# Experts stage of a gated cross-attention and mixture-of-experts block: destination rows computed on VectorE in two operations

## What was changed

VectorE takes over the destination rows, in `take_dest`, between `take_weights` and `y`: one operation compares the first column with the step's expert (read from the table `step_f` instead of an extra column of the bias row) and multiplies, and a second adds the token column and writes the integer `dest` itself. GpSimd's three small operations and their waits are gone; it waits for `dest` and `y` and issues the scatters. `take_meta`, on VectorE, now waits for VectorE's own `dest` instead of GpSimd's `destf`; ScalarE's copy of the bias row no longer waits for GpSimd; the wait for the scatters of two steps before (`sent`) moves ahead of the second operation of `take_dest`.

```diff
--- before.py
+++ after.py
@@ -881,7 +881,7 @@
         w2 = sb("w2", [P, E, FC, D])
         gate_c = sb("gate_c", [P, FC, E])
         b1g_c = sb("b1g_c", [P, FC, E])
-        b2_row = sb("b2_row", [P, E, D + 1])
+        b2_row = sb("b2_row", [P, E, D])
 
         pad_rows = sb("pad_rows", [P, E + 1, 2, ROW])
         tf = sb("tf", [P, 4, E])
@@ -895,7 +895,7 @@
 
         rows = sb("rows", [P, 2, 2, ROW])
         meta = sb("meta", [P, 2, 2, 2])
-        b2_now = sb("b2_now", [P, 2, D + 1])
+        b2_now = sb("b2_now", [P, 2, D])
         destf = sb("destf", [P, 2, 2])
         dest = sb("dest", [P, 2, 2, 1], I32)
         rT = sb("rT", [P, 2, 2, SL])
@@ -913,7 +913,7 @@
         rows_in = [sem(f"rows_in{i}") for i in range(2)]
         meta_read, turned, rT_ready = (sem(n) for n in ("meta_read", "rows_turned", "rT_ready"))
         h_done, gelued, y_done, y_ready = (sem(n) for n in ("h_done", "gelued", "y_done", "y_ready"))
-        destf_step, dest_ready, w1_ready, b2_ready = (sem(n) for n in ("destf_step", "dest_ready", "w1_ready", "b2_ready"))
+        destf_ready, dest_ready, w1_ready, b2_ready = (sem(n) for n in ("destf_ready", "dest_ready", "w1_ready", "b2_ready"))
         w_split, sw1_split, xs_split = sem("w_split"), sem("sw1_split"), sem("xs_split")
         sent = [sem(f"sent{i}") for i in range(2)]
         biased = sem("biased")
@@ -1092,7 +1092,6 @@
                     if c == 2:
                         if not isinstance(t, int) or t >= 2:
                             ac.wait_ge(y_ready, t - 1)
-                            wait_apart(ac, destf_step, t * 2 - 2)
                         ac.activation(b2_now[:, par, :], b2_row[:, bass.ds(e, 1), :].rearrange("p a d -> p (a d)"),
                                       ACT.Copy).then_inc(b2_ready, 1)
                     if c % 2 == 0:
@@ -1176,7 +1175,6 @@
                 split_tokens(q + 2, q % 2)
                 keep(q, q % 2)
             ve.wait_ge(biases_in, 48)
-            ve.tensor_copy(b2_row[:, :, D], cst[:, C_EXP:C_EXP + E])
             ve.tensor_tensor(b1g_c[:, :, :], b1g_c[:, :, :], gate_c[:, :, :], ALU.mult).then_inc(biases_ready, 1)
             first = max(4, NQ - 2 - E)
             for q in range(4, first):
@@ -1199,7 +1197,7 @@
             def take_meta(t, par, i):
                 ve.wait_ge(rows_in[par], i * 16 + 16)
                 if not isinstance(t, int) or t >= 2:
-                    ve.wait_ge(destf_step, (t - 1) * 2)
+                    ve.wait_ge(dest_ready, t - 1)
                 ve.tensor_copy(meta[:, par], rows[:, par, :, D:ROW]).then_inc(meta_read, 1)
 
             def take_rows(t, par):
@@ -1216,6 +1214,16 @@
                 ve.tensor_copy(w1_now[:, par, :, :].rearrange("p i f -> p (i f)").bitcast(F32R),
                                w1[:, bass.ds(e, 1), :, :].rearrange("p a i f -> p (a i f)").bitcast(F32R))\
                   .then_inc(w1_ready, 1)
+
+            def take_dest(t, par, i):
+
+                wait_apart(ve, meta_read, t + 1)
+                ve.tensor_scalar(destf[:, par], meta[:, par, :, 0], step_f[:, 0, bass.ds(t, 1)], -float(TOK),
+                                 ALU.is_equal, ALU.mult).then_inc(destf_ready, 1)
+                if not isinstance(i, int) or i >= 1:
+                    ve.wait_ge(sent[par], i * 32)
+                wait_apart(ve, destf_ready, t + 1)
+                ve.tensor_tensor(dest[:, par, :, 0], destf[:, par], meta[:, par, :, 1], ALU.add).then_inc(dest_ready, 1)
 
             ve.wait_ge(table_ready, 1)
             take_weights(0, 0)
@@ -1230,9 +1238,8 @@
             def body(t, par, i):
                 take_rows(t + 2, par)
                 take_weights(t + 3, 1 - par)
+                take_dest(t, par, i)
                 ve.wait_ge(b2_ready, t + 1)
-                if not isinstance(i, int) or i >= 1:
-                    ve.wait_ge(sent[par], i * 32)
                 ve.wait_ge(y_done, t + 1)
                 ve.tensor_tensor(y[:, par], y_ps[par][:, 0:2 * D].rearrange("p (h d) -> p h d", d=D),
                                  b2_now[:, par, 0:D].unsqueeze(1).broadcast_to([P, 2, D]), ALU.add).then_inc(y_ready, 1)
@@ -1263,23 +1270,7 @@
                 add_bias(q)
             po.wait_ge(table_ready, 1)
 
-            def place(t, par):
-
-                po.wait_ge(meta_read, t + 1)
-                if not isinstance(t, int) or t >= 2:
-                    po.wait_ge(dest_ready, t - 1)
-                wait_apart(po, b2_ready, t + 1)
-                po.tensor_scalar(destf[:, par], meta[:, par, :, 0], b2_now[:, par, D:D + 1], -float(TOK),
-                                 ALU.is_equal, ALU.mult).then_inc(destf_step, 1)
-                po.wait_ge(destf_step, t * 2 + 1)
-                po.tensor_tensor(destf[:, par], destf[:, par], meta[:, par, :, 1], ALU.add).then_inc(destf_step, 1)
-
             def body(t, par, i):
-                place(t, par)
-                if not isinstance(i, int) or i >= 1:
-                    po.wait_ge(sent[par], i * 32)
-                wait_apart(po, destf_step, t * 2 + 2)
-                po.tensor_copy(dest[:, par, :, 0], destf[:, par]).then_inc(dest_ready, 1)
                 po.wait_ge(dest_ready, t + 1)
                 wait_apart(po, y_ready, t + 1)
                 for h in range(2):
```

## What the kernel has to compute

```python
def _expert_ffn(x, w1, b1, gate, w2, b2):
    h = jax.nn.gelu((x @ w1 + b1) * gate, approximate=False)
    return h @ w2 + b2
...
topk_p, topk_i = jax.lax.top_k(probs, K)                 # K = 2 of E = 8
topk_p = topk_p / jnp.sum(topk_p, axis=-1, keepdims=True)
combine = jnp.sum(jax.nn.one_hot(topk_i, E) * topk_p[..., None], axis=-2)
moe = jnp.zeros_like(x)
for e in range(E):
    moe = moe + combine[..., e:e + 1] * _expert_ffn(x, w1[e], b1[e], gate[e], w2[e], b2[e])
```

## Where the time went without the edit

| | before |
|---|---|
| median of three runs | 1025.74 us |
| the profiled execution's own time, and its span | 1027.21 us, 1025.4 us |
| PE busy over the span | 721.9 us (70%) |
| DVE busy | 741.0 us (72%) |
| ACT busy | 554.5 us (54%) |
| POOL busy | 601.7 us (59%) |
| second-layer matmuls (L1041), 16 in a step | 1088 |
| scatters (L1286), 2 in a step | 136, 1093 ns each |
| GpSimd's `destf` L1272, `destf` L1275, `dest` L1282 | 315, 204, 186 ns each |

### One profiled run, no edit

One profiled execution on the slowest core, in us unless ns is written; L12 is line 12 of the kernel. 1 busy time (PEld: TensorE's weight loads), 2 busy tenths in 40 slices (PEclk: granted clock), 3 DMA queues, 4 the chain that ended last, 5 costly groups with the idle time before them and its releaser, 6 DMA issues. The chain is left out here.

```text
span 1025.4 us, 26459 instructions
## 1 busy us (share of the span) xinstructions
PE 721.9 (70%) x7850; PEld 570.9 (56%) x7851; DVE 741.0 (72%) x2078; ACT 554.5 (54%) x1131; POOL 601.7 (59%) x658
## 2 busy tenths in 40 slices
PE   2888778788777788777535899998888888850000
PEld 1556555555555555555424788888888888740000
DVE  5699999988999999889653975444444444436997
ACT  2777656677666677655212345555555554526553
POOL 5454666756666757665518904666666666650544
PEclk9899999999999999998856899999999999985555
DMA  4211222122212123000107201222222222215442
GB/s 119 50 38 47 59 54 61 35 66 62 63 50 59 34 67 84 28 15 30 42 31 228 65 3 52 62 61 60 62 62 62 59 62 57 62 53 153 127 119 82
DMA packets 91301, 66.19 MB, mean 65 GB/s; under 512 B 17009, under 2 KB 80753, under 8 KB 91249
## 3 DMA queue, kind: packets, MB, share of 16 engines
q1 hardware_dynamic: 70048, 35.49, 13.8%
q0 software_dynamic: 8448, 17.45, 5.4%
q10 hardware_dynamic: 12752, 12.58, 3.6%
HBM read 38.21 MB, written 23.09 MB: 60 GB/s over the span
## 5 line engine op out<-in xcount | busy, mean ns | idle before, releaser
L834 POOL TENSOR_TENSOR prob<-prob,mx 128x1024 f32<-128x1024 f32 x64 | 121.6, 1900 | 148.5 <-DVE mx L536 148.4
L1286 POOL DMA_INDIRECT expert_results<-y,dest x136 | 148.7, 1093 | 82.7 <-POOL dest L1282 56.2
L1100 ACT ACTIVATE hT<-bank,b1g_c,gate_c 128x256 f32<-128x256 f32 x272 | 138.1, 558 | 88.2 <-issue 38.5
L166 POOL DMA_INDIRECT expert_lists<-xn,slots x128 | 125.0, 977 | 66.9 <-issue 30.6
L1041 PE MATMUL bank<-w,hT 128*128 x1088 | 139.6, 281 | 24.1 <-ACT hT L1100 20.2
L1041 PEld LDWEIGHTS bank<-w,hT 128*128 128x128 f32 x1088 | 127.2, 191 | 39.2 <-issue 39.2
L366 PE MATMUL bank<-kbd,qg 128*64 128x256 f32 x1024 | 136.6, 407 | 4.6 <-DVE prob L529 2.0
L762 ACT ACTIVATE PT<-bank 128x512 f32<-128x512 f32 x128 | 70.1, 592 | 81.4 <-PE bank L377 80.4
L383 PE MATMUL bank<-w_att,aT 128*128 128x128 f32 x128 | 33.5, 347 | 94.0 <-issue 62.5
L529 DVE TENSOR_TENSOR prob<-bank,mask 128x512 f32<-128x512 f32 x128 | 86.0, 673 | 18.6 <-PE bank L366 14.0
L366 PEld LDWEIGHTS bank<-kbd,qg 128*64 128x64 f32 x1024 | 71.0, 145 | 45.3 <-issue 16.3
(11 more groups left out here) (182 smaller groups left out, 1743.3 us busy)
## 6 DMA issues: line engine op xcount, KB each, us to landing
rows<-expert_lists SPq DMA_DIRECT2D x70, 130.0 KB
yin<-expert_results SPq DMA_DIRECT2D x16, 512.0 KB, 5.3
x_all<-in_x SPq DMA_DIRECT2D x16, 256.0 KB
ctx_in<-in_ctx SPq DMA_DIRECT2D x16, 256.0 KB
pad_k<-in_mask_BxS_ik SPq DMA_DIRECT2D x16, 256.0 KB
xn2T<-x2T ACTq DMA_DIRECT2D x16, 256.0 KB
out<-res ACTq DMA_DIRECT2D x7, 512.0 KB, 3.2
expert_results<-y,dest POOLq DMA_INDIRECT x136
```

The costliest lines, as they stand in the source:

```text
L166: po.indirect_dma_start(lists[:, :], bass.IndirectOffsetOnAxis(ap=m.slots[:, par, t, k:k + 1], axis=0), m.xn2[:, par, t, :], None).then_in ...
L834: po.tensor_tensor(ps, ps, mx[:, u, :].unsqueeze(2).broadcast_to([P, H, S]), ALU.subtract).then_inc(subbed, 1)
L1100: ac.activation(hT[:, par, c, :], h_ps[par][c // 2][:, (c % 2) * SL:(c % 2 + 1) * SL], ACT.Gelu, bias=b1g_c[:, c, bass.ds(e, 1)], scale=ga ...
L1286: po.indirect_dma_start(results[:, :], bass.IndirectOffsetOnAxis(ap=dest[:, par, h, :], axis=0), y[:, par, h, :], None).then_inc(sent[par] ...
```

## Forecast, written ahead of the run

GpSimd was taken as full and holding VectorE, with TensorE nearly full behind. The earlier first layer (12.6 us), last scatter (about 2.5 us) and absorbed stall (1.6 us of TensorE) gave about -16 us: 1010 us, range 1000 to 1019.

## On the chip

New time over old: 0.9726, so faster.

The kernel took 1003.55 us (median of 4 runs, 995.86 to 1012.66) against 1028.04 us before, beside it: a ratio of 0.9726, 95% interval 0.9672 to 0.9779. Measured a second time, in another session beside the kernel before at 1028.67 us, it took 991.67 us, a ratio of 0.9599 (0.951 to 0.9688). Both say faster, by 2.7% and by 4.0%; the prediction had 1010 us, 1.5% under the 1025.74 us that it started from.

What follows compares the result with a forecast made beforehand.

Steps and rivals of the forecast that it cites:

- GpSimd was full: GpSimd's step in the stage: operations and idle time fill its 4.22 us period; the change cuts it to about 3.1 us.
- VectorE's wait for destf: VectorE's meta waits 1.5 us a step for GpSimd's destf, holding up split rows for TensorE's next first layer; this ends.
- TensorE is nearly full: TensorE in the stage: 71.71 of 80 us busy, so little of the 1.5 us wait can come through.
- the 0.57 us ahead of the second layer: Idle time before TensorE's second layer in one half of each pair: the loop's own, 0.57 us, and stays.
- 0.37 us a pair: Second to first layer on TensorE: 2.24 us falls to 1.87 in the late half; 34 pairs give 12.6 us.
- The last scatter of the stage: End of the stage: the last scatter follows its y by about 2.5 us less.
- A long step of 6.3 us near 868 us: One GpSimd stall near 870 us, costing TensorE 1.6 us, should be absorbed.
- VectorE's two operations: New work on VectorE, near 0.2 us each; its step then needs about 3.7 us, under TensorE's 4.1.
- The feared case: take_dest ahead of y issues slowly, VectorE's step reaches 4.5 us, time about 1038 us; slower was given 0.04.

## Afterwards

### Why the prediction was right in direction and too small in size

**The main cause.** The stage was paced by GpSimd's own work. Its step of 4.32 us (three small operations and two scatters, with the gaps between them) was the step of the whole stage: each gap had one length in every step, 0.84 us ahead of the first scatter, whose y had ended 2.33 us or more before. The change took it to at most 3.04 us of work and left GpSimd waiting: the first scatter now starts 0.80 us behind its y in every step, and the step became 3.79 us. Over the 69 intervals from first to last transpose that is 295.7 - 262.7 = 33.0 us, where the whole span fell by 31.4. Three small operations without use, put on GpSimd in the kernel after, brought the step back to 4.13 us and the ratio to before to 0.988; with one wait more on GpSimd, for the last of the three, as the kernel before had it, the step was 4.49 us and the ratio 1.012. One operation alone lengthened nothing (3.68 us). The Trainium skill, DMA: Bandwidth & Descriptors, section SWDGE vs HWDGE vs iDMA, says that for a DMA issued from GpSimd a core of that engine computes the descriptors in software; the trace agrees in that each scatter keeps GpSimd itself busy, for 0.98 us on average after the change.

**Right: GpSimd was full, and the change would free it.** The prediction read this off a sum and put the new GpSimd step at about 3.1 us. Two scatters of 0.98 us, 0.30 us between them and 0.78 us ahead of the first, the shortest such gap seen, give 3.04. The sum itself was loose: its terms, two scatters of 1.1 us, 0.30, 0.31, 0.20, 0.19 and 0.84 us, make 4.04 us and not the 4.22 us that it named. The gaps of 0.04, 0.08 and 0.17 us ahead of the small operations were left out, and the two scatters of that step took 1.08 and 1.01 us.

**Right, but not the cause: VectorE's wait for destf.** The 1.5 us in a step that VectorE's meta waited for GpSimd was the place where the full engine showed, not a link worth cutting by itself. With VectorE's meta freed of that wait and the work left on GpSimd, the rows landed 1.1 us ahead of their transpose where it had been 0.34 us, and still the step was 4.33 us and the ratio 1.005: ScalarE and y waited in its place.

**Wrong: "TensorE is nearly full", read from 71.71 of 80 us busy.** That put a floor of 3.86 us under the step (0.896 of 4.31), with 4.1 us taken as TensorE's step in the end. The step after is 3.79 us, under the floor, and every second one is 3.44 us. Busy time of pipelined matmuls is not work: with TensorE's load of the expert's number into a register moved ahead of the first layer in the kernel before, and the time unchanged (ratio 0.9996), the same matmuls at the same pace were busy 147.55 us in place of 152.28 in 170 us. The likely reason, argued from the rows: each time a run of matmuls breaks off, the whole record of the last one, about 0.28 us where the next would have started 0.12 us later, counts as busy. The Trainium skill, Perfetto Trace Analysis, section Identifying the Most-Contended Engine, says that matmul busy share is no good measure of how close TensorE is to its peak, and to use that of the weight loads, among others. The trace agrees: weight loads were busy 138.72 of 170 us, 3.53 us in a step of 4.32, and 155.24 of 170 after, 3.46 us in a step of 3.79. The shortest steps are 3.44 us. A floor near 3.5 us would have allowed what came.

**Wrong: the 0.57 us ahead of the second layer in every second step was taken for the loop's own, and left out of the sum.** This is the term that was mis-sized. The sum counted only 0.37 us a pair between the start of a second layer and that of the next first layer, 12.6 us for 34 pairs; in fact a pair in the middle of the stage became 2 x (4.32 - 3.79) = 1.06 us shorter. By the start times of the two traces (means over the pairs between 655 and 865 us) that stretch gave 0.38 us: 1.89 + 2.18 us became 1.71 + 1.98. The size is as forecast, but by chance: it came from both halves of the pair alike, and not from the late one alone. The stretch from transpose to second layer, which was put at nothing, gave 0.65 us, over half of the gain: 0.50 + 1.01 us became 0.22 + 0.64. The 0.57 us came from waiting too. In the kernel before, TensorE's instruction stream stands at the wait for the rows' load, and only then loads the expert's number into a register (0.3 to 0.44 us), with which the second layer is addressed. By the trace's semaphore events that wait was passed within 0.05 us of the landing in 32 of 33 steps of one half; one load landed at 703.37 us, its wait was passed at 703.40, and the second layer began at 704.64. The load starts after meta, and meta waited for GpSimd. After the change the wait is passed 0.2 us or more behind the landing in 61 of 66 steps. With the register load alone moved ahead in the kernel before, that idle time vanished, 0.90 and 0.23 us appeared ahead of the first layers, and the time was the same.

**The smaller terms.** The last scatter of the stage starts 5.5 us after the last transpose, where it was 8.0; the prediction had 2.5 us for this, but from the last transpose to the kernel's end only 1.7 us were won. A long step of 6.3 us near 868 us in the kernel before has no like of its size after (the first step, 6.8 us in both, aside), but three steps of 5.0 to 5.6 us come in it. VectorE's two operations cost 0.22 and 0.16 us, near the 0.2 us each that was taken. The feared case, in which they stretch its step beyond TensorE's, did not come true: VectorE is busy 104.22 of 170 us and waits for TensorE 0.6 us in a step (22.9 and 9.7 us between 640 and 840 us), so it needs about 3.2 us, where the prediction had 3.7.

**What stays open.** What sets the 3.7 to 3.8 us after the change was not tested. TensorE's weight loads are busy 91% of the stretch, and the second layer still begins 0.3 to 0.6 us late in every second step. Nor was each wait that the change removed tried alone on a GpSimd that has room. The same small operation takes 0.31 or 0.62 us and the same scatter 0.96 to 1.46 us, which makes up part of the difference between 4.13, 4.32 and 4.49 us. The traces show what goes with it: in the eight profiles, between 640 and 860 us, all 49 long ones of that operation (over 0.5 us) ran while VectorE made its copy w_now, for 0.45 us or more, and none of the 261 short ones did. All 119 scatters of 1.3 us or more met such a copy too, for 0.48 us or more, but so did 124 shorter ones for 0.5 us or more. No run moved the copy, so that it is the cause is not shown.

### What to carry to other kernels

Add up an engine's step with its own gaps: where every gap has the same length in every step, and the data that the engine could wait for lie ready well before it starts, that engine sets the pace even at 67% busy (here the y was ready 2.33 us or more before its scatter), and taking work off it pays until the next engine's real floor. That work and gaps fill the step proves nothing, nor does it that no gap is put down to another engine: with one useless small operation added after the change both held, while each scatter started 0.80 us behind its y. Take TensorE's floor from its weight loads or from its shortest undisturbed step, not from the busy share of its matmuls, and take an idle time ahead of a matmul for the loop's own only after looking at what its instruction stream waited for before the register load. To tell a full engine from a bad link, put useless work back on the engine, and in another run cut the link and keep the work; there look whether what the link held back really comes earlier.

### What the runs showed of the hardware that was not expected

- An operation on 128 x 2 elements on GpSimd takes 0.19 to 0.31 us (0.62 us beside VectorE's copy w_now), and in the kernel before three of them with the gaps ahead of them were 0.99 us of a step. The gap ahead of the first scatter was 0.84 us where it waited for GpSimd's own result just before (0.92 us in the run with the three useless operations and that wait), 0.69 us with the three operations and no such wait, 0.46 us at the least behind one operation, and 0.30 us between the two scatters.
- In the kernel after, in one half of the pair, VectorE and ScalarE both passed their wait for the second layer's end at 703.62 us, where its last matmul ends in the record at 702.39; in the other half, and in the kernel before, ScalarE passed it within 0.1 us of that end. The cause is not known.
